# Attention kernel: ones matmuls over some probability steps replaced by accumulating DMAs, row sums moved into the maxima's ring, a fourth score bank

## The chip, the cores and the metric

One core of one Trainium2 chip runs the whole program in one launch. The metric is the device time of one execution in microseconds; lower is better. The profile and the trace are one execution of the same program.

## The reference

A transformer block in fp32 on x of shape (2, 2048, 1024): x + layernorm(attention(layernorm(x))), then the same around a feed-forward layer with a top-2 router over 8 low-rank experts. The change touches the attention alone, which is, cut to what matters:

```python
B, S, _ = hidden_states.shape                      # 2, 2048
# 32 query heads of 32 columns, 8 key/value heads, so 4 query heads share a key head
scores = jnp.einsum('bqhd,bkhd->bhqk', q, k) * SM_SCALE
scores = jnp.where(mask[None, None], scores, jnp.finfo(scores.dtype).min)
probs = jax.nn.softmax(scores, axis=-1)
ctx = jnp.einsum('bhqk,bkhd->bqhd', probs, v).reshape(B, S, HIDDEN)
out = jnp.einsum('bsh,oh->bso', ctx, w_dense) + b_dense
```

The mask is causal within blocks of 64: a query block sees a key block if it is at most 15 blocks back, or if the key block is every eighth one. The softmax's denominator, the sum of exp(score - maximum) over the keys, is the quantity whose computation is changed.

## The kernel before

The program has three stages one after the other: `project` (layernorm, QKV, rotary), `attend` and `finish` (dense layer, router, feed-forward). All times of a stage are in the tables and rows below.

`attend` works on **units**. A unit is 512 queries of one key head of one batch, with its 4 query heads: 2 x 8 x 4 = 64 units. Four consecutive units (unit 0 to 3 of a **group**, `UPB` = 4) share the keys of one head, so there are 16 groups. Unit u sees 4, 8, 12 or 13 blocks of 128 keys.

The unit's work is laid out in **phases**, one slot per phase (`PLAN`, L639). A slot is one block of 128 keys for the 512 queries and 4 heads, or two partly masked key blocks side by side. A unit of kind 0, 1, 2, 3 has 4, 8, 9, 10 phases. For each slot:

- TensorE makes scores transposed (keys on partitions, queries on columns) head by head, into one of three PSUM banks `ps_s` (`scores`, L1121 to L1133), and waits before it for the exponent of the tile three back (L1129).
- ScalarE takes the exponent of each head's bank into `probs[gs % 4]`, 128 x (4 x 512) fp32 (`exponents`, L1009). There are 4 such buffers, so before slot gs it waits until slot gs-4 has been used by TensorE and, where GpSimd adds it, until it has been added (L1013 to L1015).
- GpSimd zeroes the masked corners with affine selects (`fix`, L918), where a slot has any.
- TensorE multiplies the probabilities by the values, with the 4 heads in the 4 column groups of the array, into `ps_o` (`weigh_v`, L1135 to L1153). It waits for the exponents and for the fix.

The denominator needs the sum of `probs` over all keys. It is formed in three ways, the slot's **role**: `TAKEN`, the first two slots of a unit, added by GpSimd into `total[w % 2]` (L950); `POOLED`, added onto `total` by GpSimd (L959); `WEIGHED`, multiplied by a matrix of ones on TensorE into the bank `ps_sum` (`weigh_ones` L1155, `sum_slot` L1164). At the end `sum_total` (L1174) multiplies `total` by ones into the same bank, in the second phase of the next unit, and ScalarE copies the bank out a phase later (`out_sum`, L994). A group has 2 + 3 + 4 = 9 `WEIGHED` slots, all of 512 columns a head but two, which are pairs of pieces (256 + 192 and 128 + 320).

Besides, TensorE computes plain scores in "chunks" of up to 512 keys into a ring of three banks `ps_m` (L725), and VectorE takes the row maxima of them for a unit some phases ahead. `place_maxima` (L597) spreads these chunks over the phases by a table of due times; `free_ring` (L762) makes a chunk wait until the item three places before it in the ring has been read.

The order on TensorE in phase k is (L1193 to L1212): the four score tiles of slot k+1 with the chunks of the phase between them, then `weigh_v` of slot k, then ones for a `WEIGHED` slot, then `sum_total` where it falls due, and one increment of `weighed`. The order on GpSimd in phase k is (L964 to L974): the addition of slot k, then the fix of slot k+1; in a unit's first phase the fix comes first. GpSimd is in order, so a fix for which TensorE waits stands behind the addition ahead of it.

All DMAs of the stage are issued by the SP queue: queries, keys and values for units ahead, the row of maxima, the outputs. GpSimd issues none.

## Time and profile before

| | us |
|---|---|
| three runs | 3265.52, 3270.24, 3275.29 (median 3270.24) |
| the profiled execution, its own time | 3268.0 |
| its span in the trace | 3266.3 |
| `project` and the start of `attend` (0 to 640) | 640 |
| `attend` (640 to 2376) | 1736 |
| `finish` (2376 to the end) | 890 |

Reading it: the windows of the stages are cut at 640 and 2376 us of the span. In a row of such windows stand: from:to, length, then busy us and instructions of PE, PEld, DVE, ACT and POOL, the granted clock of TensorE as a share of full speed, the mean busy share of the 16 DMA engines, and GB/s. The span is what the trace covers, 1.7 us less than the execution's own time. The four engines of a stage work at once, so busy times of different engines are not to be added. A matmul whose operand type is plain fp32 appears as two records (the ones matmuls and `weigh_v`), one of the scores as one. "PEld" is the load of the stationary matrix, which runs beside the matmul ahead of it.

### The profile page before, as it was taken

To read this page: it belongs to the slowest core of one execution; us is meant where nothing else is said; L and a number is where in the kernel's file an instruction comes from. 1 tells how busy PE (TensorE), PEld (TensorE's weight loads), DVE (VectorE), ACT (ScalarE), POOL (GpSimd) and SP (SyncE) were. 2 spreads that over 40 slices of the span, in tenths; PEclk is the share of its full clock that TensorE was granted. 3 is DMA by queue.
4 is the path that set the end of the run, shared out by engine and by line. 5 is a ranking of instruction groups with operands and counts; after the bars stand their busy time and mean duration, and the time that the engine had idled before them with its cause. 6 is when DMAs were issued, how large, how long until landed. Compare 5 with 4: busy or idle time off the path is not lost. (4 is left out here: it accounts for less than half of the span.)

```text
span 3266.3 us, 52620 instructions
## 1 busy us (share of the span) xinstructions
PE 3136.1 (96%) x18656; PEld 2174.2 (67%) x18656; DVE 2073.7 (63%) x5630; ACT 1352.6 (41%) x3047; POOL 1735.2 (53%) x1059
## 2 busy tenths in 40 slices
PE   7999999799999999999999999999879999999997
PEld 5888888555555555555555555555469999988886
DVE  7677765566666666666666666666435555555554
ACT  3222222156666566656666666666611111111121
POOL 2222222258887787878787878788812222222221
PEclk9999999799999999999999999999989999999998
DMA  5333332413212222222122221231152332222221
GB/s 177 117 125 126 117 110 84 124 30 81 64 34 71 73 57 59 60 68 67 51 57 67 74 64 37 68 80 38 55 186 85 88 84 78 78 78 78 78 78 39
DMA packets 214054, 260.03 MB, mean 80 GB/s; under 512 B 48160, under 2 KB 131616, under 8 KB 213792
## 3 DMA queue, kind: packets, MB, share of 16 engines
q1 hardware_dynamic: 213792, 256.68, 27.2%
q8 instruction: 148, 2.42, 0.3%
q14 instruction: 114, 0.93, 0.1%
HBM read 165.85 MB, written 90.24 MB: 78 GB/s over the span
## 5 line engine op out<-in xcount | busy, mean ns | idle before, releaser
L1019 ACT ACTIVATE probs<-ps_s 128x512 f32<-128x512 f32 (+3 forms) x2368 | 954.9, 500 | 472.3 <-PE ps_s L1131 466.1
L959 POOL TENSOR_TENSOR total<-total,probs 128x2048 f32<-128x2048 f32 (+6 forms) x288 | 809.4, 2811 | 33.1 <-POOL total L959 2.7
L1131 PE MATMUL ps_s<-qp,kp 97*128 97x512 f32 (+3 forms) x2368 | 778.6, 378 | 7.9 <-ACT probs L1019 3.9
L1131 PEld LDWEIGHTS ps_s<-qp,kp 97*128 97x128 f32 x2368 | 423.8, 191 | 383.9 <-ACT probs L1019 176.0
L1065 DVE CUSTOM_DVE_ANT_0 masked<-ps_d,mask_diag 128x512 bf16<-128x512 f32 (+2 forms) x678 | 427.3, 635 | 207.8 <-PE ps_d L1110 203.7
L1110 PE MATMUL ps_d<-kp,qp 96*128 96x512 f32 (+3 forms) x1360 | 514.9, 386 | 29.7 <-DMA ident_sb<-ident_dram 16.6
L1149 PE MATMUL ps_o<-probs,v_a 128*32 128x512 f32 (+6 forms) x4736 | 481.5, 494 | 21.8 <-POOL probs L935 13.1
L1068 DVE TENSOR_REDUCE part_max<-ps_d 128x1 f32<-128x512 f32 (+4 forms) x606 | 344.4, 572 | 112.2 <-PE ps_d L1110 103.5
L1345 POOL TENSOR_TENSOR rstd<-var_eps,minus_half_f 128x1 f32<-128x1 f32 x96 | 52.9, 551 | 549.9 <-DVE var_eps L1417 549.9
L1110 PEld LDWEIGHTS ps_d<-kp,qp 96*128 96x128 f32 x1360 | 260.9, 193 | 110.7 <-DVE part_max L1065 41.7
L329 POOL TENSOR_TENSOR swapped<-swapped,cos_sin 128x512 f32<-128x512 f32 x80 | 128.9, 1611 | 351.4 <-DVE swapped L418 351.4
L950 POOL TENSOR_TENSOR total<-probs 128x1536 f32<-128x1536 f32 (+1 forms) x64 | 275.4, 4303 | 67.7 <-ACT probs L1019 64.9
L930 POOL TENSOR_SCALAR_AFFINE_SELECT probs<-probs 128x512 f32<-128x512 f32 x256 | 163.2, 637 | 257.8 <-ACT probs L1019 257.8
L1065 DVE CUSTOM_DVE_ANT_0 masked<-ps_m,mask_diag 128x512 bf16<-128x512 f32 (+3 forms) x346 | 220.1, 636 | 94.2 <-PE ps_m L1110 93.9
L1110 PE MATMUL ps_m<-kp,qp 96*128 96x512 f32 (+4 forms) x688 | 260.8, 379 | 6.5 <-DVE part_max L1068 1.4
L479 PE MATMUL ps_qk<-xt_hi,wqk_hi 128*128 128x512 f32 x640 | 257.0, 402 | 2.1 <-DVE xt_lo L393 1.4
L479 PE MATMUL ps_qk<-xt_hi,wqk_lo 128*128 128x512 f32 x640 | 255.0, 398 | 0.0
L479 PE MATMUL ps_qk<-xt_lo,wqk_hi 128*128 128x512 f32 x640 | 253.2, 396 | 0.0
L369 ACT ACTIVATE raw<-ps_qk,bqk 128x512 f32<-128x512 f32 x80 | 55.0, 687 | 394.8 <-PE ps_qk L479 388.5
L586 PE MATMUL ps_d<-wd_hi,ctx_hi 128*128 128x512 f32 x512 | 207.1, 405 | 10.4 <-DVE a_sb L1429 6.3
L586 PE MATMUL ps_d<-wd_hi,ctx_lo 128*128 128x512 f32 x512 | 203.7, 398 | 0.0
L586 PE MATMUL ps_d<-wd_lo,ctx_hi 128*128 128x512 f32 x512 | 201.6, 394 | 0.0
(131 smaller groups left out, 5172.5 us busy)
## 6 DMA issues: line engine op xcount, KB each, us to landing
qp<-q_hi SPq DMA_DIRECT2D x128, 256.0 KB, 3.8
xin<-x_dram SPq DMA_DIRECT2D x32, 512.0 KB, 4.0
q_hi<-hi SPq DMA_DIRECT2D x64, 256.0 KB, 2.0
q_lo<-lo SPq DMA_DIRECT2D x64, 256.0 KB, 2.4
qp<-q_lo SPq DMA_DIRECT2D x64, 256.0 KB, 4.5
o_all<-o_sb SPq DMA_DIRECT2D x64, 256.0 KB, 2.2
ctx_t<-o_all SPq DMA_DIRECT2D x32, 512.0 KB, 6.2
inv<-inv_sums SPq DMA_DIRECT2D x128, 128.0 KB, 5.9
```

What stands on the lines that cost most here:

```text
L329: pool.tensor_tensor(swapped[r % 2][:], swapped[r % 2][:], cos_sin[j][:, 1, :], ALU.mult).then_inc(sin_done, 1)
L479: mm = pe.matmul(ps_qk[(j * QK_TILES + r) % 4][:], w[:, k, r * P:(r + 1) * P], x_t[j][:, k, :], start=(k == 0 and part == 0), stop=(k == K ...
L586: mm = pe.matmul(bank, parts[x_part][:, k, :], weights[w_part][:, k, cols], start=(j == 0), stop=(last and j == 3 * KC - 1))
L930: pool.affine_select(out=p, in_=p, compare_op=ALU.is_ge, fill=0.0, base=0, pattern=[[0, QPG], [1, P]], channel_multiplier=-1).then_inc(fix ...
L950: pool.tensor_tensor(into[:, :, start:TG], probs[gs % 4][:, :, start:TG], probs[(gs + 1) % 4][:, :, start:TG], ALU.add).then_inc(added, 1)
L959: pool.tensor_tensor(into[:, :, start:end], into[:, :, start:end], probs[gs % 4][:, :, start:end], ALU.add).then_inc(added, 1)
L1019: last = act.activation(probs[gs % 4][:, h, start:end], ps_s[tile % 3][:, start:end], ACT.Exp)
L1065: dve.tensor_tensor_reduce(masked[c % 2][:, 0:width], bank, mask, 1.0, NEG, ALU.add, ALU.max, into).then_inc(reduced, 1)
L1068: dve.reduce_max(into, bank, AX.X).then_inc(reduced, 1)
L1110: mm = pe.matmul(bank[:, 0:width], lhs, k[0:3 * HD, start:start + width], start=True, stop=True)
L1131: mm = pe.matmul(ps_s[tile % 3][:, start:end], kp[w // UPB % 2][0:3 * HD + 1, key * P:(key + 1) * P], qp[w % 4][0:3 * HD + 1, h, start:end ...
L1149: mm = pe.matmul(ps_o[h * HD:(h + 1) * HD, start:end], v_sb[w // UPB % 2][:, key, :], probs[gs % 4][:, h, start:end], start=(gs == slot0[w ...
```

## The change

1. The role `WEIGHED` is gone. Its place is taken by `MOVED`: GpSimd issues a DMA that carries the slot's `probs` (128 x 2048 fp32, 1 MB) into a buffer `moved`, which lies over the two buffers `ctx_hi`/`ctx_lo` of the next stage, one tensor `ctx_parts` now. The first `MOVED` slot of a unit is copied, each later one is added by the DMA itself (`accum_op`), after a wait until the one before has landed. The first one waits until TensorE has finished the unit's second phase.
2. `PLAN` is rewritten. A group still has 9 such slots (2, 3, 4 in units 1, 2, 3), all now of 512 columns a head; the two slots that are pairs of pieces and were `WEIGHED` are `POOLED`, and two whole slots that were `POOLED` are `MOVED` in exchange. In unit 2 the last two slots are both `POOLED`; in unit 3 the last one is.
3. `sum_total` multiplies `total` by ones and, in units 1 to 3, `moved` as well, into a bank of the maxima's ring (one more item in the ring for each unit). `ps_sum` goes.
4. The bank that is free is a fourth `ps_s`; scores wait for the exponent four tiles back.
5. ScalarE waits, before it overwrites a `MOVED` slot's buffer, for the DMA.

```diff
-TAKEN, POOLED, WEIGHED = "first of the sum", "added by GpSimd", "summed by TensorE"
+TAKEN, POOLED, MOVED = "first of the sum", "added by GpSimd", "added by a DMA"
...
-     [((9, 0), POOLED)], [((10, 1), WEIGHED)], [((11, 2), POOLED)]],
...
+     [((3,), MOVED)], [((10, 1), POOLED)], [((11, 2), POOLED)]],
...
+        moved = context.parts[:].bitcast(F32).rearrange("p a k c -> p (a k c)").rearrange("p (h s) -> p h s", h=QPG)
...
-        ps_s = [ps(f"ps_s{i}") for i in range(3)]
-        ps_o, ps_sum = ps("ps_o"), ps("ps_sum")
+        ps_s = [ps(f"ps_s{i}") for i in range(4)]
+        ps_o = ps("ps_o")
...
+                elif role == MOVED:
+                    pool.wait_ge(exp_done, (gs + 1) * QPG)
+                    if fix0[gs + 1] > fix0[gs]:
+                        pool.wait_ge(fix_done, fix0[gs + 1])
+                    if moved_by[gs] == moved_by[slot0[w]] + 1:
+                        if w > 1:
+                            pool.wait_ge(weighed, phase0[w] + 2)
+                        pool.dma_start(moved, probs[gs % 4][:]).then_inc(moved_in, 16)
+                    else:
+                        pool.wait_ge(moved_in, (moved_by[gs] - 1) * 16)
+                        pool.dma_start(moved, probs[gs % 4][:], accum_op=ALU.add).then_inc(moved_in, 16)
...
-                    if slots[gs - 4][3] != WEIGHED:
+                    if slots[gs - 4][3] == MOVED:
+                        act.wait_ge(moved_in, moved_by[gs - 4] * 16)
+                    else:
                         act.wait_ge(added, added_by[gs - 4])
...
-                if tile >= 3:
-
-                    pe.wait_ge(exp_done, tile - 2)
+                if tile >= 4:
+
+                    pe.wait_ge(exp_done, tile - 3)
...
+            def sum_total(w):
+                last = slot0[w + 1] - 1
+                bank = ps_m[number["sum", w, 0] % 3]
+                pe.wait_ge(added, added_by[last])
+                free_ring(pe, number["sum", w, 0])
+                two = moved_by[last] > moved_by[slot0[w]]
+                mm = weigh_ones(bank, total[w % 2], True, not two)
+                if two:
+                    pe.wait_ge(moved_in, moved_by[last] * 16)
+                    mm = weigh_ones(bank, moved, False, True)
                 return mm
...
-                for gs in slots_in[k]:
-                    if slots[gs][3] == WEIGHED:
-                        mm = sum_slot(gs)
```

How the instructions stand. First GpSimd, in a unit of kind 3, from its third slot on; `total<-total,probs` is an addition, `AFFINE_SELECT` a fix, two additions in a row are the two pieces of one slot. Before:

```order
L959 TENSOR_TENSOR total<-total,probs 128x2048 [waits added,fix_done,exp_done] x2
L930 AFFINE_SELECT probs<-probs 128x4x128 [waits exp_done]
L935 AFFINE_SELECT probs<-probs 128x4x64
L959 TENSOR_TENSOR total<-total,probs 128x4x384 [waits added,fix_done,exp_done]
L959 TENSOR_TENSOR total<-total,probs 128x4x64 [waits added]
L935 AFFINE_SELECT probs<-probs 128x2048 [waits exp_done]
L930 AFFINE_SELECT probs<-probs 128x4x128 [waits exp_done]
L935 AFFINE_SELECT probs<-probs 128x4x64
L959 TENSOR_TENSOR total<-total,probs 128x4x256 [waits added,fix_done,exp_done]
L959 TENSOR_TENSOR total<-total,probs 128x4x192 [waits added]
L930 AFFINE_SELECT probs<-probs 128x4x128 [waits exp_done]
L935 AFFINE_SELECT probs<-probs 128x4x64
```

And in the changed kernel (`ctx_parts` is `moved`; the first DMA copies, the others accumulate):

```order
L972 DMA ctx_parts<-probs 128x2048 [waits weighed,exp_done]
L946 AFFINE_SELECT probs<-probs 128x4x128 [waits exp_done]
L981 TENSOR_TENSOR total<-total,probs 128x2048 [waits added,fix_done,exp_done]
L975 DMA ctx_parts<-probs 128x2048 [waits moved_in,exp_done]
L941 AFFINE_SELECT probs<-probs 128x4x128 [waits exp_done]
L946 AFFINE_SELECT probs<-probs 128x4x64
L981 TENSOR_TENSOR total<-total,probs 128x4x384 [waits added,fix_done,exp_done]
L981 TENSOR_TENSOR total<-total,probs 128x4x64 [waits added]
L975 DMA ctx_parts<-probs 128x2048 [waits moved_in,exp_done]
L941 AFFINE_SELECT probs<-probs 128x4x128 [waits exp_done]
L946 AFFINE_SELECT probs<-probs 128x4x64
L981 TENSOR_TENSOR total<-total,probs 128x4x256 [waits added,fix_done,exp_done]
```

Between two accumulating DMAs stand one addition and the fixes of the slots around it, and each of these DMAs waits for the landing of the one before.

Second, TensorE at the end of the second phase of a unit of kind 3, where the sum of the unit before it is made. Before, with the `ps_o` rows as `weigh_v` of this phase:

```order
L1149 MATMUL ps_o<-probs,v_a 32x512 [waits exp_done]
L1149 MATMUL ps_o<-probs,v_a 32x512 x3
L1158 MATMUL ps_sum<-total,ones 32x512 [waits added]
L1158 MATMUL ps_sum<-total,ones 32x512 x3
L1131 MATMUL ps_s<-qp,kp 128x512 [waits exp_done]
```

In the changed kernel the same place has a second set of ones matmuls, over `ctx_parts`, behind a wait for the last DMA of the unit before:

```order
L1173 MATMUL ps_o<-probs,v_a 32x512 [waits exp_done]
L1173 MATMUL ps_o<-probs,v_a 32x512 x3
L1182 MATMUL ps_d<-total,ones 32x512 [waits reduced,added]
L1182 MATMUL ps_d<-total,ones 32x512 x3
L1182 MATMUL ps_d<-ctx_parts,ones 32x512 [waits moved_in]
L1182 MATMUL ps_d<-ctx_parts,ones 32x512 x3
```

The sum is written to a bank of the ring (`ps_d`), so it also waits for the reduction of the item three places before it.

Third, TensorE at the end of the third phase of that unit. Before, a `WEIGHED` slot's ones stand between `weigh_v` and the next scores:

```order
L1149 MATMUL ps_o<-probs,v_a 32x512 [waits exp_done]
L1149 MATMUL ps_o<-probs,v_a 32x512 x3
L1158 MATMUL ps_sum<-probs,ones 32x512 [waits sum_done]
L1158 MATMUL ps_sum<-probs,ones 32x512 x3
L1131 MATMUL ps_s<-qp,kp 128x512 [waits exp_done]
```

In the changed kernel scores follow `weigh_v` directly:

```order
L1134 MATMUL ps_m<-kp,qp 128x384 [waits reduced]
L1173 MATMUL ps_o<-probs,v_a 32x512 [waits exp_done]
L1173 MATMUL ps_o<-probs,v_a 32x512 x3
L1155 MATMUL ps_s<-qp,kp 128x512 [waits exp_done]
L1134 MATMUL ps_d<-kp,qp 128x512 [waits reduced]
```

The ones matmuls, and the increment of `weighed` behind them, have left the phase; the increment is now on `weigh_v`.

## Rows read from the trace of the kernel before

**Rows 1.** The page, part 1: busy us (share of the span) xinstructions.

```profile
PE 3136.1 (96%) x18656; PEld 2174.2 (67%) x18656; DVE 2073.7 (63%) x5630; ACT 1352.6 (41%) x3047; POOL 1735.2 (53%) x1059
```

**Rows 2.** Windows: attend, then one group's units of kind 1, 2, 3, 0.

```profile
640.00:2376.00 1736.00, 1688.76 (x11353) 913.70 (x11352) 1154.21 (x3728) 1045.89 (x2584) 1377.01 (x799) 0.99 0.23 60
...
1003.31:1028.54 25.23, 25.00 (x156) 12.60 (x157) 17.19 (x55) 15.29 (x36) 19.79 (x10) 1.00 0.27 79
1028.54:1061.05 32.51, 32.13 (x232) 18.27 (x233) 22.33 (x78) 20.79 (x54) 26.88 (x17) 1.00 0.06 17
1061.05:1097.96 36.91, 35.98 (x255) 20.01 (x256) 25.02 (x77) 20.82 (x55) 28.68 (x18) 1.00 0.31 86
1097.96:1110.31 12.35, 11.62 (x73) 6.18 (x74) 7.95 (x26) 8.58 (x20) 10.83 (x9) 1.00 0.59 121
```

**Rows 3.** The page, part 5: `weigh_v`, busy and mean | idle before, releasers.

```profile
L1149 PE MATMUL ps_o<-probs,v_a 128*32 128x512 f32 (+6 forms) x4736 | 481.5, 494 | 21.8 <-POOL probs L935 13.1 <-POOL probs L930 8.6
```

**Rows 4.** Timeline of PE: start us, us, engine, line, operation, operands, shapes, count.

```profile
1005.47 1.06 PE L1149 MATMUL ps_o<-probs,v_a 128*32 128x512 f32 x8
1006.47 0.44 PE L1131 MATMUL ps_s<-qp,kp 97*128 97x384 f32 x1
...
1008.37 1.06 PE L1149 MATMUL ps_o<-probs,v_a 128*32 128x512 f32 x8
1009.25 1.04 PE L1158 MATMUL ps_sum<-probs,ones 128*32 128x512 f32 x8
1010.22 0.28 PE L1118 MATMUL ps_m<-ident_sb,neg_max 128*16 128x128 f32 x1
...
1089.76 0.96 PE L1149 MATMUL ps_o<-probs,v_a 128*32 128x128 f32 x16
1090.55 0.94 PE L1158 MATMUL ps_sum<-probs,ones 128*32 128x128 f32 x16
1091.41 0.44 PE L1131 MATMUL ps_s<-qp,kp 97*128 97x384 f32 x1
```

**Rows 5.** Waits of PEld in `attend`: us in total, times, longest us.

```profile
PEld ps_s L1131 <- ACT probs L1019: 175.2, 384, 1.0
```

**Rows 6.** Timeline of PE, two score matmuls one chunk apart.

```profile
1003.55 0.48 PE L1131 MATMUL ps_s<-qp,kp 97*128 97x512 f32 x1
...
1004.10 0.40 PE L1131 MATMUL ps_s<-qp,kp 97*128 97x512 f32 x1
```

**Rows 7.** Groups by shape, POOL: busy us, mean ns | idle before.

```profile
L959 POOL TENSOR_TENSOR total<-total,probs 128x2048 f32<-128x2048 f32 x80 | 367.3, 4591 | 7.7 <-POOL total L959 2.7 <-POOL total L950 2.7
```

**Rows 8.** Timeline of POOL: the end of a unit 2, then a unit 3.

```profile
1050.50 4.29 POOL L959 TENSOR_TENSOR total<-total,probs 128x512 f32<-128x512 f32 x2
...
1074.79 0.63 POOL L930 TENSOR_SCALAR_AFFINE_SELECT probs<-probs 128x512 f32<-128x512 f32 x1 [2.70 <-ACT probs L1019]
1075.37 0.41 POOL L935 TENSOR_SCALAR_AFFINE_SELECT probs<-probs 128x256 f32<-128x256 f32 x1
1075.92 4.29 POOL L959 TENSOR_TENSOR total<-total,probs 128x1536 f32<-128x1536 f32 x2
1080.17 1.91 POOL L935 TENSOR_SCALAR_AFFINE_SELECT probs<-probs 128x2048 f32<-128x2048 f32 x1
...
1083.59 4.28 POOL L959 TENSOR_TENSOR total<-total,probs 128x1024 f32<-128x1024 f32 x2
```

**Rows 9.** DMA issues: operands, engine, count, KB each, median us to landing.

```profile
o_all<-o_sb SPq DMA_DIRECT2D x64, 256.0 KB, 2.2
...
out_dram<-f_sb SPq DMA_DIRECT2D x32, 512.0 KB, 3.2
...
w_staged<-w_qk_dram SPq DMA_DIRECT2D x5, 1024.0 KB, 8.8
...
w_staged<-w_v_dram SPq DMA_DIRECT2D x1, 1024.0 KB, 12.9
```

**Rows 10.** SP's own time to issue a DMA: ns min/median/max, first and last start.

```profile
L842 SPq DMA_DIRECT2D sums<-sum_sb x256: 215/249/739, 673.9 to 2376.9; - x128
```

More of the change, by code:

```diff
@@ L695, in attend @@
             adds += len(pieces)
+        if role == MOVED:
+            assert pieces[0][1:4:2] == (0, TG)
+            moves += 1
         added_by.append(adds)
-    items = prelude + [item for phase in items_in for item in phase]
-    assert len(items) == chunk0[-1] + UNITS
+        moved_by.append(moves)
+    for w in range(UNITS - 1):
+        items_in[phase0[w + 1] + 1].append(("sum", w, 0))
+    items = prelude + [item for phase in items_in for item in phase] + [("sum", UNITS - 1, 0)]
+    assert len(items) == chunk0[-1] + 2 * UNITS
     number = {item: i for i, item in enumerate(items)}
@@ L744, in attend @@
         added = sem("added")
+        moved_in = sem("moved_in")
         weighed = sem("weighed")
@@ L1018, in exponents @@
                 for key, start, mid, end in pieces:
-                    last = act.activation(probs[gs % 4][:, h, start:end], ps_s[tile % 3][:, start:end], ACT.Exp)
+                    last = act.activation(probs[gs % 4][:, h, start:end], ps_s[tile % 4][:, start:end], ACT.Exp)
                 last.then_inc(exp_done, 1)
@@ L1195, in _ @@
                 rows = [item for item in items_in[k] if item[0] == "row"]
-                some = items_in[k][len(rows):]
+                some = [item for item in items_in[k] if item[0] == "chunk"]
                 maxima(rows)
```

46 lines of the change are left out of this document (18 added, 28 removed).

## The prediction

> **What bounds the kernel now.** I read the busy times first: over the whole span TensorE is busy 96%, no other engine more than two thirds [rows 1]. The change touches one stage only, so I then read that stage by windows: in the 1736 us of `attend` TensorE is busy 1688.8 and GpSimd 1377.0, a share of 79% [rows 2]. TensorE is the bound, at full clock; the reader should see in the same rows how near GpSimd is in single units: 26.88 of 32.51 us in unit 2, 28.68 of 36.91 in unit 3, 10.83 of 12.35 in unit 0. Last I asked what ends TensorE's few pauses. The largest group is `weigh_v` waiting for a fix by GpSimd, 21.8 us in all [rows 3]. So GpSimd is not the bound, but its order already holds TensorE up where an addition of over 4 us stands ahead of a fix. The four units of rows 2 add up to 107.00 us; I reckon by such a group and multiply by 16.
>
> **Ones matmuls removed.** What a slot's ones cost TensorE is read from starts, since busy times of neighbours overlap [rows 4]. With ones: `weigh_v` 0.88 (1008.37 to 1009.25), ones 0.97 (to 1010.22), together 1.85. Without: 1.00 (1005.47 to 1006.47). A whole slot saves 0.85. For the two slots made of pieces, 0.79 + 0.86 = 1.65; without ones I let `weigh_v` take 0.10 more than its 0.79, as in a whole slot, so 0.76 is saved. A group has 7 whole and 2 pieced ones: 7 x 0.85 + 2 x 0.76 = 7.47 us.
>
> **Ones over `moved` added.** Three per group, each next to another set of ones. Four heads of 512 columns followed by work of the same shape take 0.88 [rows 4]: 2.64 us. Net on TensorE -4.83 us a group, **-77.3 us** in all.
>
> **Fourth score bank.** The loads of scores' weights wait 384 times, 175.2 us, for an exponent [rows 5]. Most of that wait lies under the matmul ahead, and what reaches the path is that the load is no longer hidden: the matmul shows 0.48 instead of 0.40 us [rows 6]. Bounds: 0, if the exponents only become late one tile later, and 384 x 0.10 = 38 us, if all go. One more bank gives one more exponent of slack, and the waits average 0.46 us with a longest of 1.0, so most should go: I take two thirds, **-25 us**.
>
> **GpSimd's work.** Each exchange gives up one whole addition, 4.59 us [rows 7], for a pair of pieces, 4.28 or 4.29 [rows 8]; there are two in a group, so 86.18 (the four windows of rows 2) becomes 85.6 us. To this come 9 DMA issues. No trace row shows GpSimd issuing one. The nearest is SP's issue, 0.25 us in the median and 0.74 at most [rows 10]; from above I bound it by the shortest landing of a quarter of the size, 2.2 us [rows 9], since the issue of 128 rows can't be much of the transfer. I take 1.0, nearer to SP's longest. That gives 94.6 us.
>
> **GpSimd's waits for landings.** How long 1 MB takes: stores of 256 and 512 KB land in 2.2 and 3.2 us, so 1.0 per 256 KB and 5.2 for 1 MB; loads of 1 MB, several under way at once, took 8.8 and 12.9 [rows 9]. An accumulating DMA must read its destination too and is shown by no row. I take 5.2 for the copy, and for the accumulation 7.2, two fifths above it, since only a read is doubled; its bounds are 5.2 and 12.9. Against it stands GpSimd's other work between two issues, all from rows 7 and 8: from the first to the second 4.59 (in unit 3 with a fix of 0.63); in unit 2 from the second to the third 1.04 + 4.29 + 0.63 = 5.96; in unit 3 1.04 + 4.29 = 5.33, then 1.04 + 4.28 + 1.91 = 7.23. Waits: copies 2 x 0.6, accumulations 7.2 - 5.96 and 7.2 - 5.33, together 4.3 us. GpSimd then needs 98.9 us a group, and TensorE (107.00 - 4.83 - 1.56) 100.6. Both are nearly full: the new bound is TensorE by less than 2%.
>
> Of an accumulation the Trainium skill says (Collectives: The Full Stack, "Part 3: Why 7× under link rate") that a DMA add is slower than a copy only because it reads two sources, which halves its rate. With its formula for one GpSimd DMA, 2.0 us plus bytes over 436 GB/s (DMA: Bandwidth & Descriptors, "Anatomy of one DMA"), a copy of 1 MB is an estimated 4.4 us and an accumulation 6.8; the waits would then be 2.3 us instead of 4.3 and the time little changed. No row of the trace before shows either.
>
> **What the fuller GpSimd costs TensorE.** Two places. At the end of unit 2 two additions now follow each other. From the exponents of the last slot but one, GpSimd has fix 1.04, addition 4.28, fix 1.04, addition 4.29, fix 0.63 of the next unit's first slot, 11.3 us. TensorE comes to that slot's `weigh_v` three phases later; a phase is 32.51/9 = 3.6 us now and about 3.4 after, 10.2 in all, less the 1.0 of `weigh_v` itself, and the exponents are there about 1 us before the phase begins. So 11.3 against 10.2: a stall of 1.1. At the end of unit 3, fix 1.04, addition 4.28, fix 1.91, DMA 1.0, fix 1.04, addition 4.29, fix 0.63 is 14.2 us against four phases, three of 3.45 and one of 3.1, 13.5 by the same count: 0.7, and 0.3 for the fix of 1.91 on the way. With some lag left from the waits above I put 2.7 us a group, **+43 us**. If the 21.8 us of now stay, they are in both.
>
> The maxima's ring gets 64 more items. Each is read by one copy of ScalarE right behind TensorE's last ones, and the chunk that reuses the bank comes only third in the next phase; that distance hides it, and I cost it at nothing. If ScalarE is late there, that chunk stands still and all scores behind it. ScalarE's wait for the landing before it overwrites a buffer is some two phases behind the issue, so 7.2 us fits; above 9 it does not. The last DMA of unit 3 is awaited by TensorE itself at `sum_total`: issued 1.04 + 4.28 + 1.91 + 1.0 = 8.2 us after its eighth phase began, landed at 15.4, wanted near the end of the fifth phase from there, after three of 3.4 and two of 12.35/4 = 3.1, less the 0.9 of its own ones: 15.5. There is next to no slack.
>
> **Sum.** -77.3 - 25 + 43 = -59 us. The profiled execution took 3268.0 (span 3266.3), so 3209; the median of the three runs shown is 2.2 above it: **3211 us**. About 0.3%, 10 us, is what a measurement of this kernel can tell from no change.
>
> **Rivals.**
>
> *TensorE keeps nearly all of it.* The stalls at GpSimd stay as they are, the bank gives its full 38 us: 3270 - 77 - 38 = 3155. For it: the slots are spread so that DMAs and additions alternate in most of a unit. Against it: GpSimd at 98% of TensorE's time.
>
> *GpSimd takes over as the bound, with the same time.* TensorE's 107.00 is reached when GpSimd's 85.6 + issues + waits gives 107, that is 21.4 us for both. With 4.3 of waits an issue of 1.9 us does it. Time 3270. For it: an issue for 128 rows by a general engine could well take 2 us; 1.9 is inside my bounds. It would show as idle TensorE before `weigh_v`, mostly with "POOL" as its releaser.
>
> *The accumulation is slow: slower than before.* GpSimd sits in the wait for the landing, in order, with fixes and additions behind it, TensorE waits for the fixes, ScalarE for the buffers. The waits are 3 x d less 18.5 plus 1.2. With an issue of 1.0 it decides from 12.4 us of waits, d = 9.9. At 11.4, halfway to the slowest 1 MB row, they are 16.9 and GpSimd needs 111.5: 4.5 x 16 = 72 us more, **3342**. At 12.9 it is 3414. For it: the loads of 1 MB took 8.8 and 12.9, the queries' loads share the engines (unit 0 shows a DMA share of 0.59), and `sum_total` has no slack. Against it: DMA engines are 23% busy over the stage, and the slots stand two phases apart. The skill's rule that an add has half the rate of a copy, put on the 8.8 row, would give 17.6 and a slowdown of over 200 us; I count it into this rival.
>
> *The change doesn't do what it says* (a DMA that is silently no accumulation, or ones that stay): the order rows show both as described; 1%.
>
> **How the numbers follow.** Forecast as above, between 3155 and 3258: 0.55, the first rival's better end included. Same within 0.3%: 0.14. Slower: 0.31, a third of it above 3360. The range 3160 to 3360 leaves out about 0.1 above and 0.07 below. As most of the chance stands on the side of a gain, but cases of both signs are inside, the likeliest case's own range is 3160 to 3258.
>
> **What would show it.** In the profile after: nine slots' ones a group gone and three sets over `ctx_parts` in their place; `attend` about 59 us shorter; GpSimd's share up from 79% to over 90% with DMA issues counted; waits of score loads for exponents from 175 to under 60 us; `weigh_v`'s idle from 21.8 to about 65. The forecast is wrong in its mechanism if the DMA queue of GpSimd shows over 9 us from issue to landing, if GpSimd's gaps at the DMA rows exceed 1.9 us, or if idle of TensorE ends mostly with a DMA.

## The result, and the profile after

| | median us | runs |
|---|---|---|
| before | 3269.5 | 3265.52 to 3275.29 (4) |
| after | 3325.3 | 3319.08 to 3335.01 (4) |

The change is slower: 1.0172 times the time before, 95% interval 1.0142 to 1.0202. The forecast was 3211, so the mistake is 114 us, with the wrong sign. The profiled execution took 3319.1.

The page of the change: busy times, then three of its groups.

```profile
PE 3103.3 (94%) x17632; PEld 2169.0 (65%) x17632; DVE 2071.7 (62%) x5630; ACT 1356.1 (41%) x3047; POOL 1830.0 (55%) x1235
...
L1173 PE MATMUL ps_o<-probs,v_a 128*32 128x512 f32 (+6 forms) x4736 | 503.4, 514 | 98.5 <-POOL probs L941 49.4
...
ctx_parts<-probs POOLq DMA_DIRECT2D x144, 1024.0 KB, 6.9
...
o_all<-o_sb SPq DMA_DIRECT2D x64, 256.0 KB, 4.2
```

TensorE has 1024 matmul records fewer than in [rows 1], but its busy time falls by only 33 us. The reader should see two things in the `weigh_v` row. Its idle time is 98.5 us where it was 21.8 [rows 3], and the work itself became dearer: the same 4736 matmuls are busy 503.4 us, not 481.5. Nothing in the edit touches them.

Windows of the change: nearly the whole of `attend` (cut at 2440 us for every kernel in this part, though the last `weigh_v` ends at 2418 us here, at 2266 in `no_adds_after` and past 2470 in `three_banks`, so compare the clocks of these rows and not their busy times); in one group unit 2's first seven slots, then its last two with the start of unit 3; and 6 us out of these.

```profile
640.00:2440.00 1800.00, 1664.51 (x10367) 915.18 (x10367) 1151.56 (x3727) 1050.19 (x2584) 1473.84 (x975) 0.96 0.58 141
...
1027.83:1052.82 24.99, 24.51 (x157) 13.62 (x157) 17.43 (x59) 16.12 (x44) 18.91 (x13) 1.00 0.51 128
1052.82:1067.05 14.23, 12.41 (x71) 7.29 (x69) 8.15 (x31) 7.83 (x17) 13.76 (x8) 0.76 0.26 50
...
1059.00:1065.00 6.00, 5.37 (x19) 2.67 (x18) 2.93 (x9) 2.60 (x6) 5.83 (x3) 0.50 0.01 3
```

The granted clock says what made the matmuls dearer: 0.96 over the stage where [rows 2] have 0.99, 0.76 in the third row and 0.50 in the last. In the third row GpSimd is busy 13.76 of 14.23 us, TensorE 12.41. GpSimd's and TensorE's timelines of the change show the place (start us, us, engine, line):

```profile
1052.13 4.29 POOL L981 TENSOR_TENSOR total<-total,probs 128x1024 f32<-128x1024 f32 x2
1056.37 0.63 POOL L941 TENSOR_SCALAR_AFFINE_SELECT probs<-probs 128x512 f32<-128x512 f32 x1
1056.96 0.41 POOL L946 TENSOR_SCALAR_AFFINE_SELECT probs<-probs 128x256 f32<-128x256 f32 x1
1057.51 4.29 POOL L981 TENSOR_TENSOR total<-total,probs 128x512 f32<-128x512 f32 x2
1061.75 0.64 POOL L941 TENSOR_SCALAR_AFFINE_SELECT probs<-probs 128x512 f32<-128x512 f32 x1
1062.56 4.55 POOL L961 TENSOR_TENSOR total<-probs 128x2048 f32<-128x2048 f32 x1 [0.17 <-POOL probs L941]
```

```profile
1056.01 0.44 PE L1134 MATMUL ps_m<-kp,qp 96*128 96x384 f32 x1 [0.22 <-DVE part_max L1089]
1057.42 0.96 PE L1173 MATMUL ps_o<-probs,v_a 128*32 128x128 f32 x16 [0.97 <-POOL probs L946]
...
1059.05 0.63 PE L1155 MATMUL ps_s<-qp,kp 97*128 97x512 f32 x1
...
1062.44 1.94 PE L1173 MATMUL ps_o<-probs,v_a 128*32 128x512 f32 x8 [0.63 <-POOL probs L941]
...
1065.84 0.40 PE L1155 MATMUL ps_s<-qp,kp 97*128 97x512 f32 x1
```

Three additions follow each other on GpSimd, and each of the first two holds up the select behind it. TensorE waits 0.97 us for slot (11, 2), then a score matmul lasts 0.63 instead of 0.40, `weigh_v` 1.94 instead of the 1.06 of [rows 4]; it waits again, and by 1065.84 a score matmul is back at 0.40. That is TensorE at its lower level, 1.2 instead of 2.4 GHz, behind a pause of 1 us. Summed over the `weigh_v` rows of the 16 groups, TensorE waits at the end of unit 1 for 17.5 us, at the last slot of unit 2 for 18.1, at the first of unit 3 for 13.5, at its slot (3,) for 24.9, at unit 0's first for 13.1. Counted in the same way, the kernel before has 0, 0, 0.7, 11.2 and 0 at these places.

### The profile page after: what moved, and what is told of

Its sections match the earlier page's. It is cut to its first block and busy times, and to the rows that moved or that the text cites. A ratio compares the mean times of both kernels' runs of the same rounds, so it can differ in the third digit from the quotient of the medians.

```text
span 3317.3 us, 50940 instructions
## 1 busy us (share of the span) xinstructions
PE 3103.3 (94%) x17632; PEld 2169.0 (65%) x17632; DVE 2071.7 (62%) x5630; ACT 1356.1 (41%) x3047; POOL 1830.0 (55%) x1235
## 5 line engine op out<-in xcount | busy, mean ns | idle before, releaser
L981 POOL TENSOR_TENSOR total<-total,probs 128x1024 f32<-128x1024 f32 (+6 forms) x320 | 796.0, 2488 | 74.8 <-ACT probs L1043 40.9
L1155 PEld LDWEIGHTS ps_s<-qp,kp 97*128 97x128 f32 x2368 | 439.8, 196 | 345.2 <-ACT probs L1043 153.7
L1173 PE MATMUL ps_o<-probs,v_a 128*32 128x512 f32 (+6 forms) x4736 | 503.4, 514 | 98.5 <-POOL probs L941 49.4
L1089 DVE CUSTOM_DVE_ANT_0 masked<-ps_d,mask_diag 128x512 bf16<-128x512 f32 (+3 forms) x686 | 433.5, 636 | 210.8 <-PE ps_d L1134 207.6
L1134 PEld LDWEIGHTS ps_d<-kp,qp 96*128 96x128 f32 x1368 | 268.1, 197 | 132.2 <-DVE part_max L1089 64.4
L587 PE MATMUL ps_d<-wd_hi,ctx_parts 128*128 128x512 f32 x1024 | 334.1, 403 | 10.6 <-DVE a_sb L1444 6.5
L1089 DVE CUSTOM_DVE_ANT_0 masked<-ps_m,mask_diag 128x512 bf16<-128x512 f32 (+2 forms) x338 | 214.9, 636 | 99.2 <-PE ps_m L1134 97.0
L1173 PEld LDWEIGHTS ps_o<-probs,v_a 128*32 128x32 f32 x4736 | 104.5, 111 | 235.8 <-POOL probs L941 74.7
L587 PEld LDWEIGHTS ps_d<-wd_hi,ctx_parts 128*128 128x128 f32 x1024 | 192.6, 191 | 52.0 <-issue 6.9
```

Of the source, the lines that this page charges most:

```text
L587: mm = pe.matmul(bank, parts[x_part][:, k, :], weights[w_part][:, k, cols], start=(j == 0), stop=(last and j == 3 * KC - 1))
L981: pool.tensor_tensor(into[:, :, start:end], into[:, :, start:end], probs[gs % 4][:, :, start:end], ALU.add).then_inc(added, 1)
L1089: dve.tensor_tensor_reduce(masked[c % 2][:, 0:width], bank, mask, 1.0, NEG, ALU.add, ALU.max, into).then_inc(reduced, 1)
L1134: mm = pe.matmul(bank[:, 0:width], lhs, k[0:3 * HD, start:start + width], start=True, stop=True)
L1155: mm = pe.matmul(ps_s[tile % 4][:, start:end], kp[w // UPB % 2][0:3 * HD + 1, key * P:(key + 1) * P], qp[w % 4][0:3 * HD + 1, h, start:end ...
L1173: mm = pe.matmul(ps_o[h * HD:(h + 1) * HD, start:end], v_sb[w // UPB % 2][:, key, :], probs[gs % 4][:, h, start:end], start=(gs == slot0[w ...
```

## The experiments

### 1. Is it the DMAs?

`no_dma` leaves the DMAs out and marks them as landed, `thin` moves 64 of the 2048 columns, `copies` makes all of them plain copies. In the first two the second set of ones reads `total` again, so what was moved is left out of the sums; in the third only a unit's last moved slot is in them.

```diff
-pool.dma_start(moved, probs[gs % 4][:], accum_op=ALU.add).then_inc(moved_in, 16)
+pool.sem_inc(moved_in, 16)                       # no_dma
+pool.dma_start(moved, probs[gs % 4][:]).then_inc(moved_in, 16)         # copies
```

> The DMAs that add up slots are left out (GpSimd's own increment stands in for the landing, so the denominator lacks nine slots a group), the second set of ones reads the other sum again; all else as in the change. If the loss comes from the DMAs (their landing that ScalarE waits for, their issue on GpSimd), this runs clearly faster than the kernel before: the gain of TensorE, 60 to 100 us, shows, so 3170 to 3210 us, with no fall of the granted clock inside the attention stage and no idle of ScalarE that a DMA ends. If the loss comes from the new order of additions on GpSimd (two pooled slots in a row at the end of unit 2, a pooled slot at the end of unit 3), TensorE's waits for fixes stay near 98 us, the clock still falls some 20 times, and the time is 3260 or more.

> Each of the 144 DMAs carries 64 of its 2048 columns (the denominator lacks the rest), so GpSimd issues as many DMAs of 128 rows as in the change, but they land early and load the DMA engines little. If the landing and the traffic are the cause, this is as fast as the kernel without DMAs, within 15 us. If GpSimd's issue time (0.6 and 0.87 us, 112 us in all) is the cause, it stays within 20 us of the change, 3305 or more. Half way says both.

> All 144 DMAs are plain copies of 1 MB (so only the last slot of a unit is in the sum); order, waits and number of the DMAs are those of the change. The copy landed in 4.7 us in the median where the addition took 7.7. If the length of the landing decides, ScalarE's 83 us of waiting for DMAs all but go, and with them most falls of the clock: 3230 to 3260 us. If traffic or GpSimd's order decides, it stays above 3290 us.

Measured: `no_dma` 3315.7 (ratio 1.0135, 1.0115 to 1.0155), `thin` 3311.0 (1.0125, 1.0102 to 1.0148), `copies` 3309.7 (1.0119, 1.0103 to 1.0134). Without any DMA the kernel is still 44 us slower than the kernel before of its batch. So with four score banks issue, traffic and landings together are worth some 10 us of the 56; `thin` and `copies`, which keep the issues, gain 14 and 16. My main rival, the slow accumulation, is out. This also fixes the prices (trace of the change, groups of POOL):

```profile
L975 POOL DMA_DIRECT2D ctx_parts<-probs x96 | 83.4, 869 | 39.4 <-ACT probs L1043 26.5 <-POOL probs L946 8.0 <-issue 3.4
L972 POOL DMA_DIRECT2D ctx_parts<-probs x48 | 28.8, 600 | 36.9 <-PE ps_d L1182 24.8 <-PE ps_m L1182 9.2 <-ACT probs L1043 2.4
```

A copy's issue holds GpSimd 0.60 us, an accumulation's 0.87. Copies landed in 4.7 us in the median, accumulations in 7.7.

### 2. What is the fourth bank worth?

`three_banks` is the change with three score banks. `three_banks_ones` adds to that ones matmuls for every moved slot, written to the idle bank and read by no one.

```diff
                 for gs in slots_in[k]:
                     mm = weigh_v(gs)
+                for gs in slots_in[k]:
+                    if slots[gs][3] == MOVED:
+                        mm = weigh_ones(ps_fill, probs[gs % 4], True, True)
```

> The change with three score banks as before (one PSUM bank is left unused). My prediction gave the fourth bank 25 us, between 0 and 38. If that holds, this is 3345 to 3355 us, and the waits of score weight loads for exponents rise from 154 us. If the bank is worth nothing since ScalarE is late for other reasons, it is within 8 us of the change.

> three_banks (the change with three score banks, 3390 us) with nine ones matmuls groups put back in each group of units as filler, into the bank left free and unread: the TensorE work of ones_new_order and the DMAs too. Theory A, the saved matmuls only turn into waits for GpSimd, at a falling clock: no slower than three_banks though it does 1152 or more matmuls more, 3355 to 3385 us, with a higher granted clock (0.97 and up against 0.953). If saved matmuls do save: 3390 plus about 77 to 100: 3465 to 3490.

Measured: `three_banks` 3389.6 (1.0355, 1.0334 to 1.0375), `three_banks_ones` 3394.9 (1.0377, 1.0360 to 1.0393). The bank gives 64 us where GpSimd runs late, far above my bound of 38. And 1152 matmul records more, 9 sets of ones a group at the 0.85 us of [rows 4] or 122 us of TensorE's time, cost nothing that these runs can tell. The `weigh_v` group and the stage's window of `three_banks`:

```profile
L1173 PE MATMUL ps_o<-probs,v_a 128*32 128x512 f32 (+6 forms) x4736 | 514.6, 524 | 70.0 <-POOL probs L946 40.5
...
640.00:2440.00 1800.00, 1672.96 (x10130) 908.79 (x10129) 1157.85 (x3727) 1034.52 (x2528) 1432.41 (x949) 0.94 0.56 137
```

and of `three_banks_ones`:

```profile
L1174 PE MATMUL ps_o<-probs,v_a 128*32 128x512 f32 (+6 forms) x4736 | 488.6, 500 | 41.7 <-POOL probs L942 31.3
...
640.00:2440.00 1800.00, 1720.61 (x11198) 906.85 (x11198) 1150.07 (x3726) 1019.09 (x2509) 1427.51 (x944) 0.98 0.55 137
```

The useless matmuls take up part of the pauses, and the granted clock goes from 0.94 to 0.98. Over the whole span TensorE is idle for 179.2 us instead of 227.4, which is 48 of the 122; the rest is hidden by the other matmuls, which are cheaper at the higher clock (`weigh_v` 488.6 us instead of 514.6). In this pair, where GpSimd runs late, removing work from TensorE removed nothing from the time: it came back partly as waiting and partly as a lower clock.

### 3. Is it GpSimd's additions?

`light_pool` leaves one addition a group out (slot (10, 1)'s, in its two pieces, which the sums then lack). `no_adds_before` and `no_adds_after` leave all of GpSimd's additions out, the latter also the DMAs; selects, ones matmuls and waits stay, and the ones matmuls read a `total` of constants.

```diff
-                        pool.tensor_tensor(into[:, :, start:end], into[:, :, start:end],
-                                           probs[gs % 4][:, :, start:end], ALU.add).then_inc(added, 1)
+                        pool.sem_inc(added, 1)
```

> The change, but GpSimd leaves out the two adds of the slot (10, 1) in each group (the sums lack that slot; all else runs as in the change): about 4.3 us less on GpSimd a group, just where two slots that it adds stand next to each other at the end of unit 2. Theory A: the pauses at the last phases of unit 2 and the first of unit 3 go, and with them about half the idle and the half clock stretches; those at the end of unit 3 and of unit 1 stay: 3225 to 3275 us. Theory B, the DMAs or their issue: 3305 to 3325 us.

> The kernel before, with GpSimd's adds into total left out (the sums lack the slots that GpSimd adds; its selects, the ones matmuls and all waits stay). GpSimd has some 70 us less work per group of 107 us, so no select comes late. If GpSimd holds TensorE up but little before the change: 3270 less the 22 us of idle ahead of weigh_v: 3235 to 3260 us, clock about 0.99 in the attend part.

> The change, with the adds of GpSimd and the DMAs left out: TensorE does all that it does in the change. Theory A, GpSimd is the bound of the change: the idle of 98 us and the half clock go, and what was forecast for TensorE's side shows: no_adds_before less 77 of matmuls less 25 to 64 for the bank: 3110 to 3165 us. Theory B, the saved matmuls and the sum in the ring bring in waits of TensorE's own (for the maxima, for ScalarE's tiles): above 3200 us, with the idle ahead of ps_m, ps_d and ps_s matmuls.

| kernel | us | ratio to before, interval | idle before `weigh_v` |
|---|---|---|---|
| `light_pool` | 3274.8 | 1.0016, 1.0003 to 1.0028 | 64.3 |
| `no_adds_before` | 3249.1 | 0.9934, 0.9919 to 0.9949 | 1.8 |
| `no_adds_after` | 3162.8 | 0.9669, 0.9655 to 0.9684 | 4.8 |

The first line of the pages of `no_adds_before` and `no_adds_after`, and the window of the latter:

```profile
PE 3135.4 (97%) x18656; PEld 2174.5 (67%) x18656; DVE 2070.6 (64%) x5630; ACT 1350.9 (42%) x3047; POOL 652.0 (20%) x693
...
PE 3041.3 (96%) x17632; PEld 2143.0 (68%) x17632; DVE 2066.2 (65%) x5630; ACT 1349.5 (43%) x3047; POOL 653.3 (21%) x693
...
640.00:2440.00 1800.00, 1745.18 (x11059) 1015.47 (x11058) 1228.46 (x3923) 1070.06 (x2621) 326.65 (x458) 0.99 0.27 71
```

This is the decisive pair. With GpSimd out of the way the edit saves 86.3 us, where my two terms for TensorE came to 102; the clock is 0.99. So the saving is there, and the sum in the ring holds little up: over the span TensorE is idle for 120.6 us, against 112.0 in `no_adds_before`. GpSimd's additions cost the kernel before 21 us, and the change 162 (with its DMAs). The pages also say in what form. With the same matmuls, TensorE is busy 3103.3 us in the change and 3041.3 in `no_adds_after`, 62 us more, and idle 93 us longer; in the kernel before GpSimd's additions make it 0.7 us busier and 18 us more idle. A single addition of 4.3 us a group is worth 50 us.

### 4. What does a pause cost?

`before_pause` puts two memsets (2.0 us) on GpSimd ahead of the select of unit 3's first slot, in the kernel before.

```diff
+                if w % UPB == 3 and gs == slot0[w]:
+                    for n in range(2):
+                        pool.wait_ge(idle_set, w // UPB * 2 + n)
+                        pool.memset(context.lo[:].bitcast(F32), 0.0).then_inc(idle_set, 1)
```

> The kernel before, with two memsets of 128x1024 on GpSimd ahead of the fix of unit 3's first slot, in each of the 16 groups: nothing but a wait of TensorE of some 1 to 2 us there, no change on TensorE, no DMA. It measures what such a pause costs in all. If only the pause counts: 3270 plus 16 times the idle that the trace shows (16 to 40 us), and the clock in the attend part stays near 0.99. If TensorE's clock falls behind a pause: as much again on top or more, stretches at half clock at the start of each unit 3: 3300 to 3350 us.

Measured: 3309.0 (1.0117, 1.0100 to 1.0134). The `weigh_v` group of this kernel, then its windows, the stage and the 11 us about the start of one unit 3:

```profile
L1154 PE MATMUL ps_o<-probs,v_a 128*32 128x512 f32 (+6 forms) x4736 | 490.4, 501 | 43.9 <-POOL probs L935 31.6
```

```profile
640.00:2440.00 1800.00, 1721.63 (x11408) 932.43 (x11408) 1162.14 (x3735) 1049.68 (x2586) 1410.43 (x835) 0.98 0.23 59
...
1061.05:1072.00 10.95, 9.38 (x52) 5.14 (x52) 6.51 (x20) 7.32 (x15) 10.71 (x8) 1.00 0.35 90
```

The idle time grows by 22.1 us, the execution by 38 (3309.0 against the 3270.7 of the same batch): each microsecond of such a pause costs 1.7 on average, the rest being matmuls at the lower clock (`weigh_v` busy 490.4 against 481.5). The average hides two cases. In the last window a pause of 1.42 us was followed by no fall, the clock is 1.00; by the durations of score and `weigh_v` matmuls in the 8 us behind them, 10 of the 16 added pauses were followed by matmuls at the lower clock and 6 were not.

3162.8 plus 1.73 times the change's extra idle (98.5 - 4.8 = 93.7) gives 3325, what was measured. That is in part luck, not a law: by the same sum `light_pool` (64.3) would take 3266 and took 3275, but `units12_moved` below (90.5) 3311 and took 3366, and `three_banks` (70.0) 3276 and took 3390. The idle ahead of `weigh_v` alone doesn't give the time.

### 5. The order alone, and other orders

`ones_new_order` is the kernel before with the order and roles of the change, its moved slots summed by ones (no DMA, three banks). `old_order` is the reverse: the change with the order and roles of before, the nine weighed slots moved, which needs 11 DMAs a group as two of them consist of pieces. The others are the change with these edits, P for pooled and M for moved:

```text
unit2_order    unit 2 ends 9 P, 10 P, 3 M, 11 P        (not 9 P, 3 M, 10 P, 11 P)
unit3_swap     unit 3: 3 P at the fourth place, 7 M at the ninth
units12_moved  unit 1: 1M 5P 2M 6P 3M 7P; unit 2: 5M 9P 6M 10P 3M 11P 7M
all_units      both of the last two
last_ones      the last slot of units 2 and 3 is not added by GpSimd, but
               summed by ones from its own buffer in sum_total
```

> The kernel before with nothing changed but the order and the shares of the slots, those of the change: the slots that the change adds by DMAs are summed by ones matmuls, three score banks, a bank of its own for the sum, no DMA. TensorE has one slot a group less of partial ones to do and GpSimd one more slot to add. Theory A, the order: it is slower than before by the pauses and the falls of the clock, which in the change came to some 77 us more idle ahead of weigh_v and 133 us at half clock; here the ones matmuls lengthen each phase by about a fifth of a microsecond and hide a part of it: 3290 to 3350 us, with waits at the same places (end of unit 2, start of unit 3). Theory B, the DMAs: within 10 us of 3270.

> The changed kernel with the slots in the order and with the shares that they had before: the same nine slots of a group that were summed by ones matmuls are now added by DMAs (the slots (10, 1) and (15, 6), whose tile is made of two pieces, by a DMA for each piece, so 11 DMAs a group and not 9), and GpSimd adds what it added before, one two-piece slot a group fewer than in the change. Theory A, the order: what the change lost, it lost because GpSimd's adds stand next to each other at the end of unit 2 (slots (10, 1), (11, 2) and then the first add of unit 3) and of unit 3, so that its fixes come late, TensorE pauses and its clock falls. Then this kernel keeps the saved matmuls and the fourth score bank without the pauses: 3270 less 77 of matmuls less 25 to 60 for the bank, plus 10 to 15 for the DMAs: 3150 to 3220 us, with TensorE's idle ahead of weigh_v back near 25 us and under 5 stretches at half clock. Theory B, the DMAs and their issue on GpSimd are what makes fixes late, in whatever order: no gain over the change, 3300 to 3340 us. Theory C, the sum's turn in the maxima's ring holds TensorE up: also no gain, and the waits stand ahead of ps_m matmuls.

> The change with two slots of unit 2 in the other order: (10, 1), added by GpSimd, ahead of (3,), moved by a DMA, so that (10, 1) follows the pooled (9, 0) and the last slot of the unit, (11, 2), has a moved slot ahead of it. GpSimd's work is the same in all. Theory A: the pauses of unit 2's end and unit 3's start (17 and 14 us of idle, and the clock's falls behind them) shrink, some come back at phases 5 and 6: 3280 to 3315 us. If GpSimd's whole load in unit 2 is what counts and not its order, the same as the change, 3320 to 3330.

> The change with one exchange in unit 3: slot (3,), with the 1.9 us select, is added by GpSimd at the fourth place, and (7,) is moved at the ninth; GpSimd's adds and the number of DMAs stay as they are. In the change the select came behind a pooled pair of 4.3 us, at place 8, and TensorE waited there 24.9 us in 16 groups. Spacing theory: these 24.9 us go, part of the 13.5 at the start of unit 0 too, and the clock falls there less: 3285 to 3305 us against 3325. If the loss just moves on, since GpSimd's load is the same: 3315 to 3335.

> The change with the orders of all_units in units 1 and 2 alone. In the change TensorE waited 17.5 us at the end of unit 1, 18.1 at the last slot of unit 2 and 13.5 at the first of unit 3. Spacing theory: these 49 us go, with the half clock behind them: 3235 to 3275 us. The gains of this one and of unit3_swap should add up to that of all_units; if one of them alone gives all of it, the pauses stand in for one another.

> The change with another order of the slots, and two more of them moved: unit 1 takes, behind its first two, moved and pooled slots in turn (1 M, 5 P, 2 M, 6 P, 3 M, 7 P), unit 2 too (5 M, 9 P, 6 M, 10 P, 3 M, 11 P, 7 M), and unit 3 adds slot (3,), whose select over all 2048 columns takes 1.9 us, on GpSimd at the fourth place and moves (7,) at the ninth. 11 moved slots a group and not 9, so about 2 x (4.58 - 0.9) = 7.4 us a group less on GpSimd and two more accumulations of 7 to 8 us, never two of them side by side. GpSimd-spacing theory: the places at which TensorE waited for a fix (end of unit 1, end of unit 2, start and place 8 of unit 3) have a slot ahead of them that costs GpSimd 0.9 and not 4.3 us; the 98 us of idle ahead of weigh_v shrink to 10 to 40 and the half clock with it: 3170 to 3235 us, faster than before by 1 to 3%. DMA theory (GpSimd's issues wait for the queue or for the landings, as in old_order, or ScalarE for its buffers): gains of the order are eaten by waits ahead of the issues: 3260 to 3330.

> The change, but the last slot of units 2 and 3 ((11, 2) and (15, 6)) is not added by GpSimd: TensorE sums it by ones matmuls over its pieces, in sum_total, from its own tile. 8.4 us a group less on GpSimd, 16 ones matmuls a group of 105 ns more on TensorE (27 us in all). Theory A (GpSimd's adds at the ends of units 2 and 3 are what makes the next selects late): 3325 less 50 to 90 of idle and clock, plus 27: 3260 to 3300 us. If the ends of these units do not matter: 3345 to 3355.

| kernel | us | ratio to before, interval | idle before `weigh_v` |
|---|---|---|---|
| `ones_new_order` | 3341.9 | 1.0217, 1.0202 to 1.0232 | 44.3 |
| `old_order` | 3398.0 | 1.0396, 1.0378 to 1.0413 | 133.2 |
| `unit2_order` | 3336.2 | 1.0195, 1.0175 to 1.0214 | 98.9 |
| `unit3_swap` | 3365.3 | 1.0284, 1.0261 to 1.0307 | 107.9 |
| `units12_moved` | 3365.9 | 1.0294, 1.0278 to 1.0309 | 90.5 |
| `all_units` | 3387.8 | 1.0359, 1.0344 to 1.0375 | 96.5 |
| `last_ones` | 3324.4 | 1.0176, 1.0153 to 1.0199 | 73.5 |

`ones_new_order` confirms that the order and roles alone cost 71 us. It also gives the change in three steps: order and roles +71 (3270.6 to 3341.9), ones replaced by DMAs, second set of ones and ring +48 (to `three_banks`, 3389.6), fourth bank -64 (3325.3). So with three banks taking the ones out cost time; and `three_banks_ones`, which has the same ones work, is 53 us slower than `ones_new_order`. The second sets of ones account for an estimated 42 of that (48 at 0.88 us [rows 4]), the DMAs and the ring for what is left; that was not separated. Besides, with each order `place_maxima` lays its chunks out anew, which these kernels do not keep apart from the order of the slots.

My five attempts at something better gained nothing: `unit3_swap`, `units12_moved` and `all_units` are 40 to 63 us slower than the change, `unit2_order` and `last_ones` can't be told from it. `old_order`, for which I expected 3150 to 3220, came out 178 us above that. The traces show a reason for part of this. Waits of GpSimd and ScalarE in `all_units`:

```profile
POOL ctx_parts L975 <- DMA ctx_parts<-probs: 163.4, 60, 7.0
...
ACT probs L1043 <- DMA ctx_parts<-probs: 154.9, 40, 7.4
```

In the change these waits were 83.1 us on ScalarE and next to none on GpSimd. Three moved slots two short phases apart do not fit landings of 7 to 8 us, and GpSimd stands in the wait with selects queued behind it: ahead of unit 1's last slot TensorE idles 39.3 us in `all_units` and 40.4 in `units12_moved`, in the change 15.2. In `unit3_swap` GpSimd's waits for landings are 48.2 us; what else makes it slower stays open. In `old_order` the extra DMAs do it at some places (timeline of POOL, end of a unit 3):

```profile
996.72 1.30 POOL L975 DMA_DIRECT2D ctx_parts<-probs  x1 [1.50 <-DMA ctx_parts<-probs]
1001.53 1.29 POOL L975 DMA_DIRECT2D ctx_parts<-probs  x1 [3.51 <-issue]
1002.31 1.75 POOL L940 TENSOR_SCALAR_AFFINE_SELECT probs<-probs 128x512 f32<-128x512 f32 x2
```

Two DMAs of pieces for one slot: a landing is awaited 1.50 us, the second issue starts 3.51 us after the end of the first for no reason that the trace names, and the select, for which TensorE waits 5.4 us, stands behind both. `last_ones` took 25 us of idle away and put about as much work on TensorE: no change.

### 6. Orders laid out from the durations

For the last two kernels I stepped through GpSimd, TensorE and the landings with the durations of the traces, and chose orders by that. Both start from `last_ones`. The order of `spread_a` (T taken, P pooled, M moved, L by ones at the sum):

```text
unit 0: 0T 3T 2P 1P
unit 1: 4T 0T 6P 2M 7P 5P 3M 1P
unit 2: 8T 3T (11,2)P 6M (9,0)P 4M (10,1)P 7P 5L
unit 3: 12T 11T 3M (13,4)P 9M (14,5)P 7M (15,6)P 8P 10L
```

> last_ones with the slots in a new order in every unit, laid out by stepping through the durations of the traces (adds 4.58, 3.48, 2.38 and 1.28 us, selects 0.6, 0.4 and 1.9, issues 0.6 and 0.9, landings 7.6): slots whose select is due stand behind a cheap one of GpSimd, full slots (without a select) behind a dear one, two moved slots and not three in a unit but three in unit 3 (7 a group and not 9), the last slot of units 2 and 3 a full one summed by ones (8 ones matmuls a group). GpSimd has as many adds as the kernel before, or more. If the place of the work decides: the 98 us of idle ahead of weigh_v fall below 30, the attend part's clock goes to 0.98 or 0.99, and the time is 3165 to 3220 us, below both kernels. If GpSimd's load as such or the landings decide: 3290 and above, with its busy time at over 85% of each unit.

> As spread_a with another order, whose moved slots stand further apart (at least three phases in units 1 and 3, two in unit 2), so that it bears landings of up to 9.5 us. If landings of over 8 us hold spread_a up, this one is the faster of the two; if they do not, it is 5 to 15 us slower, by its waits at the end of unit 3: 3175 to 3235 us.

Measured: `spread_a` 3215.9 (0.9832, 0.9816 to 0.9848), `spread_b` 3216.8 (0.9839, 0.9822 to 0.9856). Both beat the kernel before by 53 us and the change by 109. The page of `spread_a`, and its windows: the stage, and the same 14.23 us in which the change fell to 0.76 (the clock only, the work in it is another).

```profile
PE 3083.1 (96%) x17888; PEld 2159.0 (67%) x17888; DVE 2072.5 (64%) x5630; ACT 1357.6 (42%) x3047; POOL 1819.5 (57%) x1203
...
L1175 PE MATMUL ps_o<-probs,v_a 128*32 128x512 f32 (+6 forms) x4736 | 484.2, 496 | 12.9 <-POOL probs L946 9.7
```

```profile
1052.82:1067.05 14.23, 14.01 (x96) 8.31 (x95) 11.50 (x33) 8.81 (x26) 12.32 (x11) 1.00 0.45 108
...
640.00:2440.00 1800.00, 1734.64 (x11048) 984.38 (x11048) 1203.66 (x3844) 1068.52 (x2607) 1483.21 (x960) 0.98 0.52 133
```

GpSimd is busy 1819.5 us, 0.6% less than the change's 1830.0, and 119 us more than in `last_ones` (1700.0), which was 109 us slower. TensorE even has 256 matmul records more than the change. So it is not the load of GpSimd as such: it is what stands ahead of the selects. Here a dear addition is mostly followed by a slot that needs no select, and a slot that needs one mostly stands behind a cheap instruction; the idle before `weigh_v` is 12.9 us, less than before the change. That I did not separate: fewer moved slots (7 a group, not 9) and the new order came together, so what each gives is open.

## Why the prediction was wrong

- **The failing step is "What the fuller GpSimd costs TensorE", +43 us.** `no_adds_after` against the change puts GpSimd and its DMAs at 162 us, against 21 before: +141, 98 too many. About 34 of the 98 are idle time that I did not see: `weigh_v`'s idle rose by 77 us, not by 43. I counted two places, the ends of units 2 and 3, and each by its last hand-over. The two slots where I put a whole stall came out near their forecast (sums over 16 groups, above the kernel before): the first slot of unit 3 12.8 us against 17.6, the first of unit 0 13.1 against 11.2. At slot (3,) I let the select of 1.91 cost 0.3 a group; it cost 0.9 more than before ((24.9 - 11.2) / 16), as it stands behind an addition of 4.3 in a phase of 3.4. Two stalls are missing from the sum altogether: the last slot of unit 2, whose select stands behind the first of the two additions, 18.1 us, and the end of unit 1, where three additions follow each other beside short phases, 17.5. The other 64 are not idle ahead of `weigh_v`. 62 us is what the same matmuls take longer in the change than in `no_adds_after` (3103.3 against 3041.3), at a granted clock of 0.96 against 0.99. I priced a pause at its own length, at full clock throughout; `before_pause` shows 1.7 times its length on average.
- **Ones removed (-77) and the fourth bank (-25)** were a little too high together: 86 in `no_adds_after`, not 102. Of the bank alone there is no measurement without GpSimd in the way; with it, 64 us, beyond my upper bound of 38. The bound came from the loads' waits alone [rows 5], at 0.10 us each where [rows 6] show 0.08. These waits fell only from 176.0 to 153.7 us over the whole span, not to under 60 as forecast, so the way in which the bank was to help is not confirmed. In `three_banks` TensorE itself stands 45.2 us ahead of score matmuls, in the change 2.8: with exponents late the fourth bank lets TensorE go on. Why they are late there I did not separate.
- **Ones and bank were added to the stalls as if independent.** `three_banks_ones` shows they are not: where GpSimd is behind, TensorE's saved work comes back as waiting and as a lower clock. A balance of 98.9 against 100.6 us a group says nothing about where in the group each engine is late.
- **DMA terms were right in size.** Issue 1.0 taken, 0.60 and 0.87 measured; copy 5.2 taken, 4.7 measured; accumulation 7.2 taken, 7.7 measured. The fastest copy took 4.5 us and the fastest accumulation 6.8; the estimates from the Trainium skill (DMA: Bandwidth & Descriptors, "Anatomy of one DMA"; Collectives: The Full Stack, "Part 3: Why 7× under link rate") were 4.4 and 6.8, so this trace agrees with both for its fastest DMAs. The longest took 8.4 and 12.7. GpSimd's waits for landings, 4.3 us a group in the sum, were nearly none; that additions ahead of the issues had it late anyway is my reading.
- **`sum_total` has "no slack", ScalarE's buffer "fits at 7.2":** the first cost TensorE 1.2 us. The second did show: ScalarE waited 83.1 us in 26 waits, up to 6.8, half of them for the last accumulation of unit 3 (51.2 us) and half for the last of unit 1 (31.9). `no_dma`, without that wait, gained 10, so it is a small part.
- **The rivals.** The first took 115 us for TensorE's side, where the pair gives 86, and needed the stalls to stay. The second came closest in its mark in the trace: idle before `weigh_v` with "POOL" as releaser, though the issue was 0.9 and not 1.9. It is the additions more than the issues that filled GpSimd up at the wrong places. The third has the right sign and with 3342 the nearest time, but that is luck: its landings of 11.4 us were 7.7, and `no_dma` refutes it.
- **The signs that I named.** My three signs of a wrong mechanism all looked at DMAs or their issue: over 9 us to landing, gaps of GpSimd above 1.9 us at the DMA rows, idle of TensorE ended by a DMA. The first two came true only for single DMAs (at most 12.7 and 3.3 us, the median landing was 6.9), and TensorE's idle ended with a select, yet the forecast was wrong: no sign stood for stalls at other places or for the clock. GpSimd's share rose to 82%, not to over 90, and it still cost 141 us.

## What to carry to other kernels

When a second engine is nearly as full as the bound one, don't compare sums over a period: walk through it slot by slot, and ask at every hand-over how much work stands in the queue ahead of what the first engine waits for. Try "the other engine's work left out" on both kernels first; the pair tells in one step whether a saving is real and who eats it. And lay out an order by stepping through durations, landings among them; of the orders by feeling none was better than the change and four of five were clearly worse (`old_order` among them), two laid out so ran 1.6 and 1.7% faster than the kernel before.

## What the runs showed of the hardware

- A pause of TensorE of about 1 us could be followed by some microseconds at half clock (1.2 GHz): score matmuls of 0.63 instead of 0.40 us, granted clock 0.50 in 6 us behind it. It need not: of 16 added pauses, nearly all of about 1.4 us, 10 were followed by such matmuls and 6 were not. Together, 22 us of added pauses cost 38.
- Adding 1152 matmul records to a kernel with such pauses left its time where it was (3389.6 and 3394.9), with the clock up from 0.94 to 0.98.
- On GpSimd the instruction behind a DMA issue overlaps its tail and takes longer itself: behind the issue of 0.87 us at 1085.83 a select began 0.59 later and took 0.93 instead of 0.63.
- With the accumulations other DMAs were slower: the stores of `o_sb` landed in 4.2 us in the median, not 2.2 [rows 9]. The 151 MB alone do not do it: in `copies`, which moves as much, they landed in 2.5, in `thin` in 2.1.
